# Attention and feed-forward on eight cores: loads of x before the weights, the first row maxima in other projections, two pairs of PSUM banks in stage 0, and eight value products moved to stage 1

## Chip, cores and metric

The kernel runs on all 8 cores of one Trainium2 chip. Each core works on one sequence of the batch (2048 tokens of 1024 channels) with a full copy of the weights; the cores exchange nothing. The metric is the device time of the slowest core in microseconds (us), compared by medians of repeated runs.

## What is computed

```python
def _L0_attn_ref(x, Wq1, Wk1, Wq2, Wk2, Wv, Wo, bo):      # H = 16, R1 = 4, R2 = 8
    q1 = (x @ Wq1.T).reshape(b, n, H, R1); k1 = (x @ Wk1.T).reshape(b, n, H, R1)
    q2 = (x @ Wq2.T).reshape(b, n, H, R2); k2 = (x @ Wk2.T).reshape(b, n, H, R2)
    v = (x @ Wv.T).reshape(b, n, H, HEAD_DIM)
    logits = einsum(q1, k1) * einsum(q2, k2) * SCALE      # causal mask, then softmax
    return einsum(softmax(logits), v) @ Wo.T + bo
x = x + attn(layernorm(x))
x = x + ffn(layernorm(x))      # silu(x @ wg.T) * (x @ wu.T), then @ wd.T; hidden 3072
```

The product of the two score matrices of a head is one product over 4 x 8 = 32 rows, so a head's queries and keys are expanded to 32 rows, with a 33rd row that carries the negated row maximum on the query side and one on the key side. Two heads share a tile of 128 partitions, at rows 0 to 32 and 64 to 96.

## The kernel before

A core cuts its 2048 tokens into four chunks `c` of 512 tokens. All of it lies channels by tokens.

**Projections.** Per chunk: x is loaded in two halves of 1 MB (L438), cast to bf16 (`cast`, L542; for chunk 0 L1026) and squared (L874); `stats1` forms mean and mean square with 16 matmuls (L618, L621) in banks 0 and 1; VectorE takes the variance (`variance`, L987), ScalarE the reciprocal root (`rstd_first`), and `normalise` writes `xn` in eight pieces (L998 for chunk 0 only, L1000). `project(c)` forms three products of eight matmuls each into banks 4, 5 and 6 (L633); of these, the first waits for each of the eight pieces. Then follow 16 steps `j`: `expand(c, j)` (L646 to L650) into banks 4 to 7, a ScalarE copy (L905, L908), a VectorE multiply (L1040, L1042) into `Q33` or `K33`; and beside it `values(c, j)`, the value products, into banks 2 and 3 (L666). PE's order is `project(c)`, `stats1(c + 1)`, then the 16 steps. In chunk 3 only half of the values are formed here, and each of the steps 0 to 7 also has one round of maxima.

**A round of maxima** (`maxima`, L682, with four mask matmuls at L696 where it lies on the diagonal) scores 128 queries of a head pair against up to 512 keys, in two PSUM banks; VectorE reduces it to row maxima (`reduce_round`, L1009). Head pair group `G` = 8c + p has 4(c + 1) rounds. With the last, L1017 writes the negated maxima; SP turns them with a transposing DMA (`max_turn`, L466) and copies them into row 33 of the queries (`max_rows`, L472, L473). `scores` of a group waits for this. All rounds of the stages use one pair of banks, `A_PS` (banks 2 and 3), so before each round PE waits for the reduction of the round before:

```python
if na > 0:
    e.wait_ge(a_red, na)
```

**Stages.** Stage `c` does attention for chunk c, 8 groups of NK = 4(c + 1) slots, one slot for 128 keys. The order of PE in a slot is written out by hand: `scores` into banks 0 and 1 (L730, and masks), the slot's first round of maxima, `weigh` of the slot before (L749), fill units, a second round if one is due, more fill units. ScalarE takes the exponentials (L928) and after a group copies the weighed sums (L937); SP moves their denominators into columns (L481, L482), VectorE inverts them in the group's successor's last slot (L1057, L1061), a fill unit `rb` spreads them (L779, four matmuls) and VectorE multiplies them in (L1076, L1077). SP's order per group is `max_turn(G+1)`, `sums_to_columns(G-1)`, `max_rows(G+1)`, a load of the residual.

**Fill units.** `SECTIONS[n]` is the list of other PE work spread evenly over the slots of stage n. One unit is one matmul, or nothing. Section 0 holds six `rb` and the last four value products of chunk 3 (`val`, eight matmuls each, L766, two units per slot in the last 16 slots). Section 1 holds, for chunk 0, the output projection (`wo`, L790), the second layernorm, the gate and up products (L812) and part of the down products (L824). `rest` and the units of `apply` are empty units: they only give the layernorm's chain (GpSimd L558, VectorE L1093) time. Fill work uses banks 6 and 7 in turn. `done_in` places the evictions of ScalarE and VectorE in the same slots.

**Loads at the start.** SP issues the two small constants, both halves of chunk 0's x, the three expansion matrices, both halves of chunk 1's x, masks and bias, then chunks 2 and 3. GpSimd's queue issues the three projection weights (L532) at once, and the value weights (L535) when the second half of chunk 0's x has landed; both cast float32 to bf16 on the way.

## Time and profile before

| | us |
|---|---|
| median of 3 runs | 1212.84 |
| lowest, highest | 1211.41, 1235.88 |
| profiled execution, its own time | 1211.92 |
| its span (slowest core, core 1) | 1210.4 |
| spans of the eight cores | 1201.1 to 1210.4 |

Times inside the trace are counted from the start of core 1's span. The profiled execution's own time is 1.5 us above its span, which is what lies around the span. The projections last until about 170.9, stage 0 from there to 244.5 us.

### The profile page before, as it was taken

To read this page: it belongs to the slowest core of one execution; us is meant where nothing else is said; L and a number is where in the kernel's file an instruction comes from. 1 tells how busy PE (TensorE), PEld (TensorE's weight loads), DVE (VectorE), ACT (ScalarE), POOL (GpSimd) and SP (SyncE) were. 2 spreads that over 40 slices of the span, in tenths; PEclk is the share of its full clock that TensorE was granted. 3 is DMA by queue.
4 is the path that set the end of the run, shared out by engine and by line. 5 is a ranking of instruction groups with operands and counts; after the bars stand their busy time and mean duration, and the time that the engine had idled before them with its cause. 6 is when DMAs were issued, how large, how long until landed. Compare 5 with 4: busy or idle time off the path is not lost.

```text
span 1210.4 us, 20236 instructions; the slowest of 8 cores (1201.1 to 1210.4 us)
## 1 busy us (share of the span) xinstructions
PE 1090.6 (90%) x6240; PEld 439.4 (36%) x6240; DVE 637.0 (53%) x821; ACT 550.1 (45%) x732; POOL 433.2 (36%) x567
## 2 busy tenths in 40 slices
PE   2888878798999998988999999999999999989998
PEld 0333334333333333333333333333333333434343
DVE  2455666778555445765565556776666511441111
ACT  3455554444544432534555543555556555223310
POOL 1234500014544532143454432233333331266651
PEclk9799985987999999889999999999999999999999
DMA  8510241132788789755776874522222243444454
GB/s 213 124 70 1 38 81 32 31 63 47 127 122 135 122 139 188 137 98 123 134 145 125 213 167 133 106 88 89 72 81 80 74 155 114 131 148 144 144 157 122
DMA packets 70918, 136.51 MB, mean 113 GB/s; under 512 B 23264, under 2 KB 23392, under 8 KB 70560
## 3 DMA queue, kind: packets, MB, share of 16 engines
q0 software_dynamic: 41232, 107.77, 42.0%
q1 hardware_dynamic: 29584, 27.45, 7.6%
q8 instruction: 56, 0.92, 0.3%
q14 instruction: 46, 0.38, 0.1%
HBM read 142.32 MB, written 29.36 MB: 142 GB/s over the span
## 4 chain that ended last, share of the span: by engine, by line
PE 72%; DVE 12%; issue 7%; ACT 5%; DMA 3%; POOL 1%; SPq 0%; DVEq 0%; ACTq 0%; POOLq 0%
PE ps L812 26%; PE ps L824 10%; PE ps L749 10%; PE ps L730 7%; PE ps L682 5%; DVE mpart L1009 5%; PE ps L790 4%; PE ps L666 2%; PE ps L633 2%; ACT Pt L928 1%; DMA xf<-xT 1%; PE ps L696 1%; PE ps L801 1%; DVE xn L1000 1%; DVE actg L1098 1%
## 5 line engine op out<-in xcount | busy, mean ns | idle before, releaser
L1009 DVE TENSOR_REDUCE mpart<-ps 128x2 f32<-128x1024 f32 (+2 forms) x320 | 340.6, 1064 | 222.8 <-PE ps L682 136.0
L928 ACT ACTIVATE Pt<-ps 128x1024 bf16<-128x1024 f32 (+1 forms) x320 | 286.4, 895 | 291.5 <-PE ps L730 175.9
L812 PE MATMUL ps<-xn,ring 128*128 128x512 bf16 x1536 | 370.8, 381 | 25.8 <-DVE actg L1098 18.2
L812 PEld LDWEIGHTS ps<-xn,ring 128*128 128x128 bf16 x1536 | 145.7, 98 | 212.4 <-issue 55.3
L594 POOL DMA_DIRECT2D ring<-wscr x187 | 103.2, 552 | 300.2 <-PE ps L812 138.1
L824 PE MATMUL ps<-h,ring 128*128 128x512 bf16 x768 | 182.2, 382 | 1.8 <-DVE resid L1102 1.6
L749 PE MATMUL ps<-Pt,VO 128*128 128x512 bf16 (+3 forms) x640 | 181.8, 368 | 0.0
L682 PE MATMUL ps<-K,Q 33*128 33x512 bf16 (+3 forms) x640 | 118.2, 363 | 33.4 <-DVE mpart L1009 31.9
L1098 DVE SCALAR_TENSOR_TENSOR actg<-th,ps 128x512 f32<-128x512 f32 x96 | 65.8, 685 | 123.0 <-ACT th L966 122.7
L730 PE MATMUL ps<-Q,K 33*128 33x512 bf16 (+3 forms) x640 | 119.4, 369 | 10.1 <-ACT Pt L928 8.1
L563 POOL TENSOR_TENSOR h<-actg,cen 128x512 bf16<-128x512 f32 x96 | 122.6, 1278 | 3.4 <-ACT cen L963 1.8
L824 PEld LDWEIGHTS ps<-h,ring 128*128 128x128 bf16 x768 | 74.0, 98 | 89.9 <-issue 7.9
L963 ACT ACTIVATE cen<-ps 128x512 f32<-128x512 f32 x96 | 57.4, 598 | 75.8 <-PE ps L812 75.6
L966 ACT ACTIVATE th<-ps 128x512 f32<-128x512 f32 x96 | 57.4, 598 | 72.6 <-PE ps L812 72.3
L730 PEld LDWEIGHTS ps<-Q,K 33*128 33x128 bf16 x640 | 31.7, 93 | 146.8 <-issue 146.8
L596 POOL DMA_DIRECT2D ring<-wgT x40 | 23.0, 575 | 149.9 <-PE ps L790 110.5
L790 PE MATMUL ps<-attn,ring 128*128 128x512 bf16 x256 | 64.1, 394 | 2.7 <-DVE resid L1081 2.4
L749 PEld LDWEIGHTS ps<-Pt,VO 128*128 128x128 bf16 x640 | 39.5, 99 | 73.3 <-issue 61.5
L1102 DVE TENSOR_TENSOR resid<-resid,ps 128x512 f32<-128x512 f32 x32 | 21.9, 684 | 77.3 <-PE ps L824 77.3
L696 PE MATMUL ps<-maskrhs_sb,masklhs_sb 64*128 64x64 bf16 x1024 | 61.4, 199 | 0.0
L666 PE MATMUL ps<-wv,xn 128*128 128x512 bf16 x224 | 58.7, 379 | 0.0
L696 PEld LDWEIGHTS ps<-maskrhs_sb,masklhs_sb 64*128 64x128 bf16 x1024 | 51.2, 101 | 19.4 <-issue 3.5
(77 smaller groups left out, 859.9 us busy)
## 6 DMA issues: line engine op xcount, KB each, us to landing
ring<-wscr POOLq DMA_DIRECT2D x187, 256.0 KB, 3.2
wscr<-ring POOLq DMA_DIRECT2D x80, 256.0 KB, 5.6
ring<-wgT POOLq DMA_DIRECT2D x40, 256.0 KB, 5.2
ring<-wuT POOLq DMA_DIRECT2D x40, 256.0 KB, 5.2
ring<-wdT POOLq DMA_DIRECT2D x40, 256.0 KB, 5.2
xf<-xT SPq DMA_DIRECT2D x8, 1024.0 KB, 10.8
resid<-xT SPq DMA_DIRECT2D x32, 256.0 KB, 7.1
out<-resid SPq DMA_DIRECT2D x32, 256.0 KB, 3.9
```

Source lines behind the costliest of these rows:

```text
L563: e.tensor_mul(h[m], act_g[m % 2], cen[m % 2]).then_inc(h_mul, 1)
L594: e.dma_start(out=ring[slot], in_=wscr[k // 2][:, k % 2, :]).then_inc(ld_ring[slot], 16)
L666: mm = e.matmul(bank(2 + u % 2), xn[c % 2][:, k * 512 + t * 128:k * 512 + (t + 1) * 128], wv_sb[half][:, k * 512:(k + 1) * 512], start=(k ...
L682: mm = e.matmul(to[:, hh * 512:hh * 512 + wd], Q33[c][p][p0:p0 + 33, qt * 128:(qt + 1) * 128], K33[p][p0:p0 + 33, rd * 512:rd * 512 + wd], ...
L696: mm = e.matmul(to[:, c0:c0 + 64], masklhs_sb[r, m0:m0 + 128], maskrhs_sb[r, kind * 64:kind * 64 + 64], start=False, stop=(half == 1))
L730: mm = e.matmul(S_PS[:, hh * 512 + off:(hh + 1) * 512], K33[p][p0:p0 + 33, i * 128:(i + 1) * 128], Q33[c][p][p0:p0 + 33, off:512], start=T ...
L749: mm = e.matmul(PV[:, hh * 512 + off:(hh + 1) * 512], VO[:, v0:v0 + 128], Pt[n % 2][:, hh * 512 + off:(hh + 1) * 512], start=(i == 0), sto ...
L790: mm = e.matmul(fb, ring[t % RING][:, k * 128:(k + 1) * 128], attn[k], start=(k == 0), stop=(k == 7))
L812: mm = e.matmul(fb, ring[t % RING][:, k * 128:(k + 1) * 128], xn2[k], start=(k == 0), stop=(k == 7))
L824: mm = e.matmul(fb, ring[t % RING][:, k * 128:(k + 1) * 128], h[8 * j + k], start=(j == 0 and k == 0), stop=(j == 2 and k == 7))
L928: e.activation(Pt[n % 2].rearrange("p (a t) -> p a t", a=2)[:, :, off:512], S_PS.rearrange("p (a t) -> p a t", a=2)[:, :, off:512], AF.Exp ...
L1009: e.reduce_max(mpart[G % 2].rearrange("p (a x) -> p a x", a=2)[:, :, qt * 4 + rd:qt * 4 + rd + 1], frm.rearrange("p (a t) -> p a t", a=2)[ ...
```

## The change

1. GpSimd waits for the first half of chunk 0's x before it issues the projection weights.
2. `project` forms products 0 and 1 together, piece by piece, and then product 2.
3. The first eight rounds of maxima leave chunk 3's steps 0 to 7. Four are put into chunk 1 and four into chunk 2, at steps 4, 5, 14 and 15, in banks 0 and 1 as before. PE first waits there for the variance that reads bank 1, and `stats1(3)` waits for the fourth reduction.
4. In stage 0, rounds and `rb` take banks 2 and 3, and banks 6 and 7, in turn; each waits for the reader of the user before the last one. The first two banks that stage 1's fill work takes wait for all rounds of stage 0.
5. The four `val` leave section 0 and go into section 1 between the `apply` entries, in place of empty units. Section 1 keeps its number of units, 685, and has 32 matmuls more.

```diff
+A_STEPS = (4, 5, 14, 15)
 def base_section(n):
     else:
-        s += [("rest", c, 21, 0, 16)]
-        s += [("apply", c, kt, 0, 6) for kt in range(8)]
+        s += [("val", 3, u, 8, 8) for u in (4, 5)]
+        s += [("apply", c, kt, 0, 4) for kt in (0, 1)] + [("val", 3, 6, 8, 8)]
+        s += [("apply", c, kt, 0, 4) for kt in (2, 3)] + [("val", 3, 7, 8, 8)]
+        s += [("apply", c, kt, 0, 4) for kt in (4, 5, 6, 7)]
-    SHARE0.append(SHARE0[-1] + (1 if _n >= 8 and _n % 4 == 0 else 0) + (2 if _n >= NS[0] - 4 * len(V_LATER) else 0))
+    SHARE0.append(SHARE0[-1] + (1 if _n >= 8 and _n % 4 == 0 else 0))
 def section0():
+    return [("rb", 0, m, 4, 1) for m in range(6)]
+A0_USERS = []
+_na = 8
+for _n in range(NS[0]):
+    for _ in slot_rounds(0, _n // 4, _n % 4):
+        A0_USERS.append(("round", _na))
+        _na += 1
+    for (_kind, _c, _m) in done_in(0, _n):
+        A0_USERS.append(("rb", _c, _m))
...
+    def round_banks(na):
+        if na < 8:
+            return S_PS
+        if ("round", na) in A0_NO and A0_NO["round", na] % 2 == 1:
+            return bank(6, 2)
+        return A_PS
+    def wait_round_read(e, na, user):
+        i = A0_NO.get(user)
+        if i is None:
+            if na > 0:
+                e.wait_ge(a_red, na)
+        elif i >= 2:
+            before = A0_USERS[i - 2]
+            if before[0] == "round":
+                e.wait_ge(a_red, before[1] + 1)
+            else:
+                wait_bank_read(e, before)
 # GpSimd
+            e.wait_ge(ld_x[0], 16)
             for i, name in enumerate(("wqkT", "wq2T", "wk2T")):
 # TensorE, stats1
+                if c == 3:
+                    e.wait_ge(a_red, 4)
 # TensorE, project
-                for n in range(3):
+                for ns in ((0, 1), (2,)):
                     for k in range(8):
+                        for n in ns:
 # TensorE, steps of the projections
-                if c == 3:
+                if c == 1:
                     e.wait_ge(ld_mask, 48)
-                    if c == 3 and j < 8:
-                        maxima(j // 4, j % 4, na, S_PS)
+                    if c in (1, 2) and j in A_STEPS:
+                        e.wait_ge(p_var, c + 2)
+                        maxima(na // 4, na % 4, na)
 # TensorE, fill_units
+                            if key in A0_NO:
+                                wait_round_read(e, 0, key)
+                            elif k >= 2:
                                 e.wait_ge(f_free[k % 2], k // 2)
+                                if k < len(SECTIONS[0]) + 2:
+                                    e.wait_ge(a_red, N_ROUNDS0)
 # VectorE, steps of the projections: reduce_round follows the multiply and, at step 3, the variance
-                    if c == 3 and j < 8:
+                    if c in (1, 2) and j in A_STEPS:
```

## Rows read from the trace of the kernel before

**Rows 1.** The page: busy time of two engines, and the granted clock in 40 slices.

```profile
PE 1090.6 (90%) x6240; PEld 439.4 (36%) x6240; DVE 637.0 (53%) x821; ACT 550.1 (45%) x732; POOL 433.2 (36%) x567
PEclk9799985987999999889999999999999999999999
```

**Rows 2.** DMA issues of 0 to 150 us: KB each, median us to landing.

```profile
wqk<-wk2T POOLq DMA_DIRECT2D x1, 256.0 KB, 12.5
```

**Rows 3.** Stretches of the start: length, busy us (x) per engine, PEclk, DMA share, GB/s.

```profile
4.00:14.00 10.00, 0.00 (x0) 0.00 (x0) 0.14 (x1) 0.17 (x1) 0.00 (x0) 1.00 0.95 198
...
19.00:24.00 5.00, 3.62 (x9) 1.02 (x8) 0.59 (x1) 1.86 (x3) 1.27 (x3) 1.00 1.06 341
24.00:40.00 16.00, 5.69 (x11) 1.38 (x12) 11.13 (x17) 3.67 (x6) 1.87 (x1) 0.60 0.93 173
```

**Rows 4.** Timeline, 0 to 49 us: start, length, engine, line, operation [idle before <-releaser].

```profile
13.86 1.23 DVE L1026 CAST xb<-xf 128x2048 bf16<-128x2048 f32 x1 [11.85 <-DMA xf<-xT]
...
15.23 1.86 PE L618 MATMUL ps<-xb,avg_sb 128*128 128x512 bf16 x4 [15.23 <-DVE xb L1026]
...
18.36 1.23 DVE L1026 CAST xb<-xf 128x2048 bf16<-128x2048 f32 x1 [3.28 <-DMA xf<-xT]
...
27.79 0.69 DVE L1000 TENSOR_TENSOR xn<-xf,rstd 128x512 bf16<-128x512 f32 x1
...
38.41 6.69 PE L633 MATMUL ps<-xn,wqk 128*128 128x512 bf16 x17 [0.81 <-DVE xn L1000]
...
40.01 1.89 POOL L542 CAST xb<-xf 128x2048 bf16<-128x2048 f32 x1 [14.14 <-DMA xf<-xT]
...
50.98 0.38 PE L646 MATMUL ps<-qk,Eq_sb 128*128 128x512 bf16 x1
```

**Rows 5.** Timeline of chunk 2's steps, and a reduction of chunk 3's.

```profile
124.14 0.68 DVE L987 TENSOR_TENSOR rstd<-ps,rstd 128x512 f32<-128x512 f32 x1
...
124.36 0.38 PE L649 MATMUL ps<-qk,Ek_sb 128*128 128x512 bf16 x1
...
140.63 0.75 DVE L1042 SCALAR_TENSOR_TENSOR K<-ps,cells_sb,exsc 128x512 bf16<-128x512 f32 x1 [0.37 <-ACT exsc L908]
...
141.63 5.34 PE L633 MATMUL ps<-xn,wqk 128*128 128x512 bf16 x24 [0.81 <-DVE K L1042]
...
152.27 0.96 DVE L1009 TENSOR_REDUCE mpart<-ps 128x2 f32<-128x768 f32 x1
```

**Rows 6.** Two stretches of chunk 3's steps, the first with the eight rounds.

```profile
147.81:161.27 13.46, 11.52 (x84) 4.77 (x85) 11.28 (x17) 6.64 (x11) 2.42 (x5) 1.00 1.08 182
161.27:169.98 8.71, 6.97 (x29) 2.28 (x27) 6.16 (x10) 5.76 (x10) 0.00 (x0) 1.00 0.11 20
```

**Rows 7.** Stage 0 whole, then groups 0, 1, 3, 4 and 7, by the start of scores.

```profile
170.85:244.51 73.66, 58.52 (x518) 27.78 (x520) 48.07 (x73) 31.06 (x42) 0.00 (x0) 0.72 0.13 33
...
170.85:178.58 7.73, 5.17 (x60) 2.58 (x61) 3.47 (x5) 2.82 (x4) 0.00 (x0) 0.70 0.10 34
178.58:186.51 7.93, 6.83 (x68) 3.10 (x65) 4.22 (x8) 3.72 (x5) 0.00 (x0) 0.50 0.15 39
...
195.51:205.02 9.51, 7.94 (x72) 3.86 (x70) 6.27 (x11) 3.84 (x5) 0.00 (x0) 0.50 0.13 35
205.02:216.02 11.00, 8.98 (x76) 4.32 (x74) 6.70 (x12) 3.84 (x5) 0.00 (x0) 0.71 0.11 27
...
235.16:244.51 9.35, 6.84 (x67) 3.34 (x68) 7.21 (x10) 4.33 (x6) 0.00 (x0) 1.00 0.12 29
```

**Rows 8.** Waits in stage 0, 170.8 to 246 us: us in total, times, longest.

```profile
PE ps L682 <- DVE mpart L1009: 13.4, 20, 1.1
```

**Rows 9.** Timeline of SP's queue in the group from 178.58 us.

```profile
183.51 0.62 SPq L473 DMA_DIRECT2D Q<-mrow  x1
```

**Rows 10.** Stage 1's stretch of empty units.

```profile
283.18:298.40 15.22, 10.02 (x64) 3.32 (x64) 12.75 (x16) 7.11 (x9) 6.72 (x6) 0.61 0.02 4
```

**Rows 11.** Timeline of that stretch.

```profile
286.15 0.29 PE L730 MATMUL ps<-Q,K 33*128 33x256 bf16 x2 [1.82 <-ACT Pt L928]
```

More of the change, by code:

```diff
@@ L200, in section, with share, done_in @@
     return out + [("rb", G // 8, G % 8, 4, 1) for G in due]
-SECTIONS = [section(n) for n in range(NCH + 1)]
+def share(c, n):
+    if c == 0:
+        return SHARE0[n]
+    total = sum(u for (_, _, _, _, u) in SECTIONS[c])
+    return total * n // NS[c]
+def done_in(c, n, late=0):
+    if c == NCH:
+        return [(kind, cc, m) for (kind, cc, m, _, _) in SECTIONS[c]]
+    out, at = [], 0
+    rstd_at = 0
+    for g, (kind, cc, m, _, u) in enumerate(SECTIONS[c]):
+        at += u
+        alone = kind in ("gate", "up") and m < 23 and SECTIONS[c][g + 1][0] != "rb"
+        end = at + (late if alone else 0)
+        if kind == "rstd":
+            rstd_at = at
+        elif kind == "apply" and cc > 0:
+            end = rstd_at + 8 + 8 * m
+        if share(c, n) < end <= share(c, n + 1) or (n == 0 and end == 0) or (n == NS[c] - 1 and end > share(c, n + 1)):
+            out.append((kind, cc, m))
+    return out
+SECTIONS = [section(n) for n in range(NCH + 1)]
+A0_USERS = []
[6 more added lines that the diff above has]
+        A0_USERS.append(("rb", _c, _m))
+N_ROUNDS0 = _na
+A0_NO = {user: i for i, user in enumerate(A0_USERS)}
 BANK_NO = {}
@@ L844, in _ @@
                         if rounds:
-                            maxima(*rounds[0], na, A_PS)
+                            maxima(*rounds[0], na)
                             na += 1
```

62 lines of the change are left out of this document (20 added, 42 removed).

## The prediction

> **What bounds the kernel now.** I read the page first: TensorE is busy for 90% of the span, and the granted clock is low in the second slice and in slices 7 and 8 [rows 1]. From stage 1 on the slices are nearly all full, so the places to win are the projections and stage 0, up to 244.5 us. There I read the timeline, then the busy times by stretch, then the waits.
>
> At the start all hangs on DMA. From 4 us on the 16 engines are busy with a share of 0.93 to 1.06 until 40 us [rows 3]. The halves of chunk 0's x land just before 13.86 and 18.36, the second half of chunk 1's x just before 40.01 [rows 4]. The reader should see that the same queue runs at 341 GB/s once the projection weights are through, and at 198 or 173 while a casting load runs beside it [rows 3].
>
> In chunk 3 the eight steps with rounds take 13.46 us, the rest of the loop 8.71, and VectorE is busy for 11.28 of the 13.46 [rows 6]: copy, multiply and reduction follow one another.
>
> In stage 0 a group of four slots takes 7.7 to 11.0 us, 73.7 us in all eight [rows 7]. TensorE is idle (length less busy) for 15.1 us of them, 1.1 to 2.6 us in each group, and 13.4 us of waits are those of a round for the reduction before it [rows 8]. But in groups 1 to 3 the granted clock is 0.50, that is 1.2 GHz, and TensorE is busy for 6.8 us of 7.9 in group 1 and 7.9 of 9.5 in group 3. It is the second bound, close behind the first. The clock comes back in groups 4 to 7, the ones that hold the value matmuls.
>
> **1. x ahead of the weights, and products 0 and 1 together.** Alone on the engines x can flow at the 341 GB/s of the row instead of 198: 1.05 MB in 3.1 us. Counted from 4.2 us, the halves land near 7.5 and 10.6 instead of 13.8 and 18.3. The statistics' 16 matmuls are then bound by TensorE (1.86 us for a piece of four [rows 4], so 0.427 us each behind the first) rather than by the second half, so 0.7 us of the 7.7 is lost: the first piece of xn comes at about 21 instead of 27.79, the last at 31. The projection weights are issued near 8 instead of near 2; with the 12.5 us that the last of them took [rows 2] it lands near 21, ten us before product 2 asks for it, and the first two earlier, so they are covered, barely for product 1. Together, products 0 and 1 cost 2 x 0.427 = 0.85 us of each 1.4 us piece, so after the last piece 9 matmuls remain instead of 17: 3.4 us less, on the path if nothing else is.
>
> Something else is. The bytes are the same, the engines were already full, so the last load still lands near 40. It is chunk 1's second half, and `stats1(1)` stands ahead of the expansion on TensorE. Its cast takes 1.89 us [rows 4], so its last eight matmuls start near 41.9. TensorE has then stood idle for some us; the row of 24 to 40 us shows a granted clock of 0.60 after such idle time, and the dense run from 38.41 came back to full clock after about 6 us. So I take eight matmuls and two steps (14 matmuls) at 0.427 us: 41.9 + 3.4 + 5.1 = 50.4 less the overlap of an earlier rise, about 48, where step 2 now starts at 50.98 [rows 4]. Gain 3 us. Bounds: 0.6 us if the clock stays low all through that stretch, 6 us if chunk 1's x lands earlier, the projection's own gain of 7 + 3.4 us being the cap.
>
> The Trainium skill, "DMA: Bandwidth & Descriptors", section "Issuing engines are not separate DMA queues", says that transfers of all issuing engines end up on the same 16 engines and interleave. The trace agrees with it, with the share of 0.93 to 1.06. By that rule the weights only pass their turn to x, and the end of the whole queue near 40 us stays; without it the sum for this part would be about 10 us instead of 3.
>
> **2. Rounds moved from chunk 3 to chunks 1 and 2.** Chunk 3's first eight steps then run like its last: 8.7 us instead of 13.46, less 0 to 0.5 for the start. Gain 4.7 us. In chunks 1 and 2, step 4's round waits for the variance, which ends at 124.14 + 0.68 [rows 5], while TensorE is ready for step 5 at 124.36 [rows 5]: 0.5 us of wait and some 0.3 of work, with steps 5 to 15 queued behind on TensorE and ScalarE's root of the next chunk among those who wait for them. Step 5's round adds 0.3 more; a part is given back since VectorE has some slack. At step 14 the reduction of 384 keys (0.96 us [rows 5]) stands ahead of the last multiply, which starts at 140.63 after an idle 0.37 [rows 5]: 0.6 us later, and `project` waits for it. Step 15's reduction lies beside the projection. Together 1.4 us per chunk (0.7 to 2), 2.8 for both. The wait for the masks moves to chunk 1, when they have long landed. SP's turning of these maxima is no longer at the edge of stage 0. Net gain 1.9 us (0.5 to 3.5).
>
> In chunks 1 to 3 the new order of `project` costs nothing: its 24 matmuls are the same (5.34 us [rows 5], 0.216 each behind the first), and ScalarE's first two evictions fit beside the third product's 1.7 us.
>
> **3. Stage 0, two pairs of banks and no value matmuls.** These have to be counted together. For each group three floors stand. VectorE: busy 3.5 and 4.2 us in groups 0 and 1, then rising from 6.3 in group 3 to 6.7 in group 4 and 7.2 in group 7 [rows 7], and about 0.3 to 0.5 us of unhidden semaphores. SP: in the group from 178.58 the second row of maxima goes out at 183.51 [rows 9], behind the denominators and so behind the copy of the weighed sums; if it lands some 2 us later (an estimate, bounded by the next scores at 186.51), that is 7.0 us after the group's start. The next group's scores cannot start sooner. TensorE: at 1.2 GHz the rows give 6.8 (group 1) and 7.9 (group 3, with `rb`; group 2 is like it). For groups 4 and 5 without value matmuls I take 7.9 as well. Group 7 (and 6, like it) is busy for 6.8 at full clock, of which 8 x 0.216 = 1.7 are value matmuls; the 5.1 left would be at most 10.2 at half clock; I take 8.2, an estimate nearest to group 3's 7.9, with a little for wider rounds.
>
> Which clock? The value matmuls were the dense work. In group 0, which starts at full clock and has none, the clock fell. With the stalls gone the groups hold 5.1 us of work at full clock, and the floors above keep them at 7 us or more, so much idle time stays at that clock. So I expect stage 0 to be at 1.2 GHz for most of its length, with TensorE the bound: groups of 6.3, 7.2, 8.0, 8.2, 8.2, 8.2, 8.5 and 8.5 us, 63.1 together. Gain 10.6 us, 10.5 in the sum. At the low end, if each turn still loses half of its idle time, 5 us; at the high end 16, below.
>
> The wait before `rb` is new: behind it on TensorE stand the next scores. Its turn was read by the round before the last, which is reduced by then; six of them, nothing each. The wait of stage 1's first two banks for all rounds is met when `rb` of slot 32 comes, one slot after the last round; at most 1.2 us, one reduction.
>
> **4. 32 matmuls in stage 1.** They go to the stretch from 283.18 to 298.40, where TensorE is idle for 5.2 of 15.2 us and the clock is 0.61 [rows 10]. At full clock they are 32 x 0.216 = 6.9 us. Two things pay for them: the idle time, 1.82 us of it the wait for the exponential behind the layernorm's root [rows 11], and the clock, since what runs there at 1.2 GHz (the last 11 us) would run at 2.4 if the added work keeps it up: 10.0 us of busy time become about 7. That makes 13.9 us of TensorE work in a stretch of 15.2, with VectorE busy for 12.75. I take 1.5 us for imperfect overlap. Bounds: 0, and 8.5 us if the clock still falls (10.0 + 32 x 0.427 = 23.7 against 15.2). The four ScalarE evictions (0.60 each) are covered, ScalarE being busy for 7.1 of 15.2. The first gate product, at the end of this stretch, waits for `apply`, whose places move by less than a slot.
>
> **Sum.** 3 + 1.9 + 10.5 - 1.5 = 13.9 us. Against the profiled execution, 1211.9 - 13.9 = 1198.0. The median of the runs shown is 0.9 us higher, so 1198 to 1199; I say 1198. A difference of less than 2% (24 us) is about what a measurement of this kernel can't tell from no change.
>
> **Rivals.**
>
> A, 59%: as above, 1190 to 1205.
>
> B, the clock stays up in stage 0 (13%). The stalls fed the low clock as much as the other way round; without them it may hold 2.4 GHz. For: group 7 kept 1.00 with 2.5 us idle. Against: it held value matmuls. Then VectorE and SP bound: 6.0, 7.1, 7.1, 7.1, 7.2, 7.4, 7.6 and 7.7 us, 57.2, a gain of 16.5. With 5 us at the start and 1 in stage 1 the time is 1211.9 - 5 - 1.9 - 16.5 + 1 = 1189.5, 1184 at the edge.
>
> C, the second pair of banks gives little (21%). The round's wait is where TensorE happens to stand; with it gone, SP's rows of maxima, ScalarE's exponential or a low clock take it. Stage 0 then wins about 5 us, mostly the value matmuls taken out of groups 4 to 7, and it comes to 1211.9 - 3 - 1.9 - 5 + 3 = 1205, up to 1209. By that, nearly all idle time in [rows 7] would stay.
> The Trainium skill, "TensorE: Matmul & The Clock Gate", section "HAM oscillation — how this bites in real kernels", reports a kernel in which double-buffering PSUM gave no further gain once its loop kept TensorE warm. Here the waits of 13.4 us speak against that rule; the clock of 0.50 speaks for it.
>
> D, slower (7%). One mechanism: the value matmuls held the clock up where they were and don't where they go. All of stage 0 runs at 1.2 GHz with groups as long as group 3 now, 9.5 (group 2 keeps its 9.0), and 10.2 for the last two with wider rounds: 7.7 + 7.9 + 9.0 + 3 x 9.5 + 2 x 10.2 = 73.5, no gain; and stage 1 pays the full 8.5 us. With 0.6 us from the start and 1.9 from the rounds, 1211.9 + 8.5 - 2.5 = 1218. It decides where the granted clock of 283 to 298 us stays near 0.6 and the idle time of stage 0 is not cut by half.
>
> **Numbers.** The range runs from B's better half to C's upper end, 1188 to 1209, which leaves D and the edge of B out, under 2 in 10. Faster by over 2% (below 1188.6) needs B with all bounds at their good ends: 0.08. Slower by over 2% (above 1237) is more than D gives: 0.01. Within 2%: 0.91.
>
> **What would show it.** Chunk 0's second half lands near 10 to 12 us, chunk 1's last half still near 38 to 40, step 2 of chunk 0 near 48. Chunk 3's steps take about 17.5 us in place of 22.2. Stage 0 lasts about 63 us, the waits of L682 for L1009 shrink from 13.4 to under 4 us, the granted clock there is mostly 0.50. The stretch of empty units in stage 1 is 15 to 18 us with a clock near 1. The prediction is wrong if chunk 1's x lands far from 40, if the clock in stage 0 is high, or if a different stretch beyond 300 us changes by more than 2 us.

## The result, and the profile after

| | before | after |
|---|---|---|
| median of 5 runs on the same chip | 1212.84 us | 1199.96 us |
| profiled execution | 1211.9 us | 1199.96 us |
| span of the cores in it | 1201.1 to 1210.4 us | 1189.8 to 1198.4 us |
| mean granted clock | 0.958 to 0.965 | 0.954 to 0.959 |

The ratio of the times is 0.9892, with an interval of 0.9877 to 0.9906: the kernel is 1.1% faster. The forecast was 1198.0 us with a range of 1188 to 1209. Two of the five runs of each program were disturbed, the cores of one die at a lower clock (1224 to 1339 us): they count in these medians, and in no ratio.

The lines of the new program have other numbers: the scores of a round are L726 (L682 before), its reduction L1060 (L1009), `rb` L829, the second scores L775. The page of the changed kernel, as in [rows 1]:

```profile
PE 1079.5 (90%) x6121; PEld 437.1 (36%) x6240; DVE 639.4 (53%) x821; ACT 548.9 (46%) x732; POOL 432.7 (36%) x567
...
PEclk8899985599999998999999999999999999999999
```

The busy share of TensorE is unchanged and its clock is a little lower over the whole. The time was not won by a faster engine, then. The page averages over the whole span, so I compared the start of the same instruction in both programs, on each of the 8 cores, and took the median of the cores (us from the start of the span):

```
                          before    after   difference of the part
chunk 0's expansion starts  46.46   42.97    -3.49
project(1) starts           72.57   69.08     0.00
project(2) starts          107.31  106.52    +2.70
project(3) starts          139.71  140.63    +1.71
stage 0 starts             168.92  165.38    -4.46
stage 1 starts             242.39  228.86    -9.99
  its slot 12              279.84  267.08    +0.77
  its slot 20              303.10  290.43    +0.09
  end of span             1207.35 1193.70    -0.98
```

The last line is made up of +0.2 us up to stage 2 and -1.2 us over the 740 us behind it. That last part is spread: from the start of stage 2 to the end single cores take 739 to 746 us in both programs. The two lines of stage 1 are soft: by the medians of each core's own lengths they are +1.4 and +0.5. So all that was won was won before stage 1: 3.5 us at the start, nothing in the steps of chunks 1 to 3 together, 10 us in stage 0.

**The start.** Timeline of the changed kernel (core 0, the slowest), for [rows 4]:

```profile
9.38 1.23 DVE L1077 CAST xb<-xf 128x2048 bf16<-128x2048 f32 x1 [7.36 <-DMA xf<-xT]
...
13.25 1.23 DVE L1077 CAST xb<-xf 128x2048 bf16<-128x2048 f32 x1 [2.65 <-DMA xf<-xT]
...
21.09 0.69 DVE L1050 TENSOR_TENSOR xn<-xf,rstd 128x512 bf16<-128x512 f32 x1
...
33.40 3.26 PE L676 MATMUL ps<-xn,wqk 128*128 128x512 bf16 x10 [0.38 <-DVE xn L1050]
...
39.04 1.90 POOL L580 CAST xb<-xf 128x2048 bf16<-128x2048 f32 x1 [9.93 <-DMA xf<-xT]
...
47.08 0.38 PE L690 MATMUL ps<-qk,Eq_sb 128*128 128x512 bf16 x1
```

Chunk 0's halves are there at 9.4 and 13.2 us instead of 13.9 and 18.4, the first piece of `xn` 6.7 us earlier and the last product done 8.4 us earlier (36.66 against 45.10). But the last half of chunk 1's x is cast at 39.04 instead of 40.01, and step 2 starts at 47.08 instead of 50.98. The reader should follow this one load: of the 8.4 us won in front of it, 3.9 are left behind it. Two stretches of the start, as in [rows 3], show the DMA engines full in both (a share of 0.93 and 0.98). From 4 to 8 us x moves alone, at 222 GB/s and not at the 341 that I had taken for it, so its halves came 2 to 3 us later than the 7.5 and 10.6 of the forecast:

```profile
4.00:8.00 4.00, 0.00 (x0) 0.00 (x0) 0.00 (x0) 0.00 (x0) 0.00 (x0) 1.00 0.93 222
...
24.00:39.00 15.00, 10.38 (x29) 2.58 (x28) 8.73 (x11) 1.91 (x1) 2.07 (x1) 0.62 0.98 201
```

**Chunk 3's steps**, which held the eight rounds in [rows 6], last 18.6 us on the core shown, up to the start of stage 0. The 22.2 us of [rows 6] stop 0.9 us ahead of it (169.98 against 170.85), so the length to compare is 23.0 us before, and 4.5 us are gone; the forecast of 17.5 for 22.2 stands beside 17.7:

```profile
147.95:166.52 18.57, 15.62 (x62) 5.26 (x65) 11.51 (x16) 12.17 (x20) 1.62 (x4) 1.00 0.75 135
```

**Stage 0.** Stretches by group, as in [rows 7] (groups 0, 1, 4, 5 and 7, then the whole stage), and the waits in it, for [rows 8] (us in total, times, longest):

```profile
166.52:173.13 6.61, 5.46 (x62) 2.53 (x64) 2.65 (x4) 2.82 (x4) 0.00 (x0) 0.65 0.13 40
173.13:180.23 7.10, 6.26 (x67) 3.01 (x66) 4.67 (x9) 3.73 (x5) 0.00 (x0) 0.50 0.10 21
...
195.80:204.31 8.51, 7.12 (x68) 3.33 (x67) 6.21 (x11) 3.73 (x5) 0.00 (x0) 0.50 0.18 44
204.31:213.34 9.03, 7.10 (x60) 3.08 (x58) 6.73 (x11) 3.73 (x5) 0.00 (x0) 0.50 0.14 36
...
221.81:229.92 8.11, 7.37 (x60) 3.10 (x58) 6.59 (x8) 3.73 (x5) 0.00 (x0) 0.50 0.12 32
166.52:229.92 63.40, 55.06 (x480) 24.97 (x488) 46.55 (x70) 28.92 (x39) 0.00 (x0) 0.52 0.15 39
```

```profile
PE ps L829 <- DVE mpart L1060: 3.9, 4, 1.6
PE ps L775 <- ACT Pt L978: 1.8, 3, 1.1
```

TensorE is busy for 55.1 of 63.4 us, at a mean clock of 0.52 (0.50 in groups 1 to 7 on every core); before it was busy for 58.5 of 73.7. So 8.3 us of idle time are left of 15.1. The wait of a round for the reduction before it (13.4 us before) is no longer among the longest. In group 1 SP sends the second row of maxima out at 178.02, 4.9 us after the group's start, as in [rows 9], and the next scores start at 180.23:

```profile
178.02 0.62 SPq L509 DMA_DIRECT2D Q<-mrow  x1
```

What came up in its place is a wait of `rb`, which did not exist before. Its place in the timeline:

```profile
205.05 0.20 DVE L1108 RECIPROCAL dinv<-dcol 128x8 f32<-128x8 f32 x1
...
205.43 0.43 DVE L1112 CAST dexp<-dinv 128x512 bf16<-128x512 f32 x1 [0.17 <-DVE dinv L1108]
205.77 1.55 DVE L1060 TENSOR_REDUCE mpart<-ps 128x2 f32<-128x1024 f32 x2
207.24 1.01 PE L829 MATMUL ps<-ident_sb,dexp 128*128 128x128 bf16 x4 [1.59 <-DVE mpart L1060]
```

The bank that `rb` takes belongs to the round before the last, and the reduction of that round, the first of the two at 205.77, was queued behind the inversion of the denominators on VectorE. It is the work ahead of a reduction in its queue, not its own length, that makes the wait.

**Stage 1.** The first round of slot 32, and the stretch of empty units with 32 more matmuls (slots 12 to 20 of stage 1), for [rows 10]:

```profile
232.37 0.61 PE L726 MATMUL ps<-K,Q 33*128 33x512 bf16 x2 [1.83 <-DVE mpart L1060]
```

The same round in the kernel before (core 0) waited for half as long:

```profile
243.34 0.61 PE L682 MATMUL ps<-K,Q 33*128 33x512 bf16 x2 [0.87 <-DVE mpart L1009]
```

The first two slots of stage 1 take 6.1 us on every core of the changed kernel and 4.9 on seven cores before. And the stretch:

```profile
268.23:291.57 23.34, 19.99 (x137) 8.49 (x140) 18.52 (x23) 12.71 (x17) 10.86 (x9) 1.00 0.03 6
```

Its eight slots take 23.35 us and took 23.26 before, by their starts in the table above (22.8 by the median of each core's own length); the clock in it went from 0.71 to 1.00. The added matmuls were paid for by idle time and by the clock, as forecast.

### The profile page after: what moved, and what is told of

The parts are those of the page before. It is cut to its first block, busy times and chain, and to the rows that moved or that the text cites. A ratio compares the mean times of both kernels' runs of the same rounds, so it can differ in the third digit from the quotient of the medians.

```text
span 1198.4 us, 20129 instructions; the slowest of 8 cores (1189.8 to 1198.4 us)
## 1 busy us (share of the span) xinstructions
PE 1079.5 (90%) x6121; PEld 437.1 (36%) x6240; DVE 639.4 (53%) x821; ACT 548.9 (46%) x732; POOL 432.7 (36%) x567
## 4 chain that ended last, share of the span: by engine, by line
PE 70%; DVE 10%; issue 7%; DMA 5%; ACT 5%; POOL 1%; SPq 1%; DVEq 0%; ACTq 0%; POOLq 0%
PE ps L862 25%; PE ps L874 10%; PE ps L794 10%; PE ps L775 7%; PE ps L726 5%; DVE mpart L1060 4%; PE ps L840 3%; DMA xf<-xT 3%; PE ps L710 2%; ACT Pt L978 2%; PE ps L676 1%; PE ps L740 1%; PE ps L851 1%; DVE actg L1149 1%; DVE K L1093 1%
## 5 line engine op out<-in xcount | busy, mean ns | idle before, releaser
L1060 DVE TENSOR_REDUCE mpart<-ps 128x2 f32<-128x1024 f32 (+2 forms) x320 | 340.1, 1064 | 213.8 <-PE ps L726 133.0
L862 PE MATMUL ps<-xn,ring 128*128 128x512 bf16 x1497 | 365.8, 380 | 28.8 <-DVE actg L1149 18.9
L874 PE MATMUL ps<-h,ring 128*128 128x512 bf16 x747 | 179.0, 381 | 3.2 <-DVE resid L1153 1.7
L794 PE MATMUL ps<-Pt,VO 128*128 128x512 bf16 (+3 forms) x601 | 174.0, 368 | 6.9 <-issue 6.5
L726 PE MATMUL ps<-K,Q 33*128 33x512 bf16 (+3 forms) x640 | 120.5, 371 | 21.1 <-DVE mpart L1060 19.2
L775 PE MATMUL ps<-Q,K 33*128 33x512 bf16 (+3 forms) x640 | 120.3, 372 | 8.1 <-ACT Pt L978 6.1
L775 PEld LDWEIGHTS ps<-Q,K 33*128 33x128 bf16 x640 | 31.7, 94 | 145.6 <-issue 145.6
L840 PE MATMUL ps<-attn,ring 128*128 128x512 bf16 x249 | 63.3, 395 | 4.0 <-DVE resid L1132 3.0
L794 PEld LDWEIGHTS ps<-Pt,VO 128*128 128x128 bf16 x640 | 39.2, 99 | 73.7 <-issue 62.1
```

What stands on the lines that cost most here:

```text
L726: mm = e.matmul(to[:, hh * 512:hh * 512 + wd], Q33[c][p][p0:p0 + 33, qt * 128:(qt + 1) * 128], K33[p][p0:p0 + 33, rd * 512:rd * 512 + wd], ...
L775: mm = e.matmul(S_PS[:, hh * 512 + off:(hh + 1) * 512], K33[p][p0:p0 + 33, i * 128:(i + 1) * 128], Q33[c][p][p0:p0 + 33, off:512], start=T ...
L794: mm = e.matmul(PV[:, hh * 512 + off:(hh + 1) * 512], VO[:, v0:v0 + 128], Pt[n % 2][:, hh * 512 + off:(hh + 1) * 512], start=(i == 0), sto ...
L840: mm = e.matmul(fb, ring[t % RING][:, k * 128:(k + 1) * 128], attn[k], start=(k == 0), stop=(k == 7))
L862: mm = e.matmul(fb, ring[t % RING][:, k * 128:(k + 1) * 128], xn2[k], start=(k == 0), stop=(k == 7))
L874: mm = e.matmul(fb, ring[t % RING][:, k * 128:(k + 1) * 128], h[8 * j + k], start=(j == 0 and k == 0), stop=(j == 2 and k == 7))
```

## The experiments

All are the changed kernel with one thing edited unless said otherwise. "Stage 0 starts" and the like are again medians of the eight cores in the profiled execution. Each comparison is with the kernel before, on the same chip.

**1. `one_pair`: stage 0's rounds all in the first pair of banks.**

```diff
-        if key in A0_NO:
-            return bank(2 if A0_NO[key] % 2 == 0 else 6)
...
-        if ("round", na) in A0_NO and A0_NO["round", na] % 2 == 1:
-            return bank(6, 2)
...
-        i = A0_NO.get(user)
+        i = None
```

> The changed kernel with one part undone: all rounds of stage 0 in banks 2 and 3 again, rb in banks 6 and 7. The value products stay in stage 1. Theory 1 (the second pair of banks is what wins in stage 0): the waits of a round for the reduction before it come back, 10 us or more, stage 0 takes about 68 to 70 us instead of 63.4, and the kernel is some 6 us slower than the changed one, about 1206 us. Theory 2 (rival C: taking 32 value matmuls out of stage 0 is what wins, the waits were only where TensorE stood): stage 0 stays near 64 to 65 us and the time near 1200.

Measured: 1211.47 us, ratio 0.999 (0.9977 to 1.0003). Stage 0 takes 75.3 us, more than the 73.5 of before. Whole stage 0 on one core, and the first of its waits (round for reduction, the old wait):

```profile
165.55:240.80 75.25, 60.24 (x486) 27.34 (x488) 48.08 (x72) 29.60 (x39) 0.00 (x0) 0.51 0.13 33
```

```profile
PE ps L722 <- DVE mpart L1054: 11.3, 18, 1.1
```

With the value matmuls gone, the second pair of banks is worth 11.8 us of stage 0: without it the change gains nothing that can be told from zero. Taking the value matmuls out with one pair left the stage 1.8 us longer than before, though it held 32 matmuls less: the clock of groups 4 to 7 was 0.71 to 1.00 in the kernel before (medians of the cores) and is 0.50 here on six of the eight cores, with 0.67 in group 7 of the other two. That is the mechanism of rival D at work; in the changed kernel the second pair outweighs it.

The Trainium skill, "TensorE: Matmul & The Clock Gate", section "HAM oscillation — how this bites in real kernels", reports a kernel in which double-buffering PSUM gave no further gain. That kernel's loop kept TensorE warm, and this stage has a granted clock of 0.50. Here the second pair gave 11.8 us of 75, so the case differs: the wait between two rounds lay on the path.

**2. `vals_stage0`: the value matmuls back in groups 4 to 7 of stage 0, both pairs kept.**

```diff
+        if m >= 2:
+            s.append(("val", 3, m + 2, 8, 8))
...
-        s += [("val", 3, u, 8, 8) for u in (4, 5)]
...
```

> The changed kernel with the four value products back in stage 0, eight matmuls in the third slot of groups 4 to 7, in turn with the rounds on the two pairs of banks; section 1 has its empty units again. Theory 1 (TensorE is the bound in stage 0 and has room in stage 1's layernorm): groups 4 to 7 gain 1.7 to 3.4 us each, stage 0 takes 70 us or so, stage 1's layernorm stretch is no shorter than in the changed kernel, and the kernel is about 6 us slower than it. Theory 2 (the dense value matmuls hold the clock up): the granted clock of groups 4 to 7 is 0.8 to 1 instead of 0.50, the groups are hardly longer, and the time is within 2 us of the changed kernel.

Measured: 1206.33 us, ratio 0.9947 (0.9928 to 0.9967); stage 0 takes 69.0 us. Group 5 and the whole stage on one core, and its first wait (`rb` again):

```profile
207.20:217.81 10.61, 7.87 (x69) 3.48 (x68) 6.68 (x11) 4.23 (x6) 0.00 (x0) 0.84 0.12 28
...
166.84:236.40 69.56, 59.73 (x519) 26.77 (x520) 45.95 (x70) 30.93 (x43) 0.00 (x0) 0.68 0.16 35
```

```profile
PE ps L831 <- DVE mpart L1062: 5.3, 4, 1.9
```

With two pairs, taking the value matmuls out is worth 5.5 us in stage 0, though the clock with them in is higher (0.57, 0.83, 0.83 and 1.00 in groups 4 to 7 against 0.50). Taking them out thus has opposite signs in stage 0: +1.8 us with one pair, -5.5 with two. The two comparisons are not quite the same move: here eight value matmuls stand in one slot and take a turn at the two pairs, in the kernel before two stand in each slot of the second half, in banks that no round uses. What that placing is worth was not tried. The second pair alone, in this form, gives 4.4 us of stage 0, and both edits together 10.

**3. `dense_one` and `dense_stage0`: one or two more matmuls of 512 columns in each of the 40 rounds.** They compute nothing that is used. They fill TensorE to see what bounds the stage.

```diff
+                if 8 <= na < N_ROUNDS0:
+                    for t in range(1):          # 2 in dense_stage0
+                        e.matmul(to[:, (t % 2) * 512:(t % 2 + 1) * 512],
+                                 VO[:, t * 129:t * 129 + 128], K33[p][:, 0:512], start=True, stop=True)
```

> The changed kernel with two more matmuls of 512 columns ahead of each round of stage 0, 80 in all, written to the round's banks and then overwritten by it; they compute nothing that is used. Theory 1 (the low clock of stage 0 comes from its thin matmuls, and half a clock is what makes TensorE the bound): the granted clock rises to 0.9 or more for most of the stage, the 80 matmuls cost 17 us at 2.4 GHz but the rest is twice as fast, and stage 0 stays within 3 us of 63.4. Theory 2 (the clock is set by something else and stays at 0.50): the 80 matmuls cost 34 us, stage 0 takes 90 us or more.

> The changed kernel with one matmul of 512 columns, computing nothing that is used, ahead of each round of stage 0, 40 in all (the run with two of them had the clock at 1.00 from group 1 on, and groups 2 to 7 took 48.8 us in place of 49.8). Theory 1 (TensorE at half clock is the bound in groups 2 to 7, and the clock needs only some denser work): the clock is at 1.00 again, TensorE has 1.1 us less to do per group, and groups 2 to 7 take about 47 us, the whole stage 62 to 63. Theory 2 (at full clock VectorE with its inversions and the rb behind them bounds, not TensorE): groups 2 to 7 stay at 48 to 49 us. Theory 3: one is too few, the clock falls to 0.50 in some groups, and they take 9 us and more.

Measured: one more, 1219.98 us, ratio 1.0047 (1.0028 to 1.0065), stage 0 81.7 us; two more, 1202.75 us, ratio 0.9926 (0.9901 to 0.9951), stage 0 66.1 us. Stage 0 of `dense_one`, then of `dense_stage0`:

```profile
165.31:246.66 81.35, 80.03 (x527) 30.27 (x528) 47.41 (x71) 29.62 (x39) 0.00 (x0) 0.52 0.11 30
```

```profile
166.19:232.27 66.08, 61.01 (x568) 25.02 (x568) 46.88 (x71) 29.43 (x39) 0.00 (x0) 0.95 0.15 37
```

With one more, TensorE is busy for 80.0 of 81.4 us at 0.52 and the stage is 18.2 us longer: the 40 x 0.427 = 17.1 us of work at 1.2 GHz are all on the path, and none of them went into the 8.3 us of idle time. That is what a stage bound by TensorE at half clock would do, as the sum assumed. It is not a proof by itself, as each added matmul also holds back the round behind it and so that round's reduction. On core 5 the clock came up in groups 6 and 7 (0.68 and 1.00), and the stage took 76.4 us there. With two more the clock is 1.00 from group 1 on, on four of the eight cores, and the stage takes 65.6 us there, by the medians of the starts 2.6 us longer than without. On the other four the clock is low for a part of it, and it takes 66.8 to 73.5 us. What stage 0 would take at full clock with nothing added (rival B's 57 us) no run shows: the 7.3 to 8.7 us of groups 1 to 7 here hold 2.2 us of added work each (10 x 0.216).

**4. `rb_later`: the copies `rb` one slot later.**

```diff
-    SHARE0.append(SHARE0[-1] + (1 if _n >= 8 and _n % 4 == 0 else 0))
+    SHARE0.append(SHARE0[-1] + (1 if _n >= 8 and _n % 4 == 1 else 0))
```

> The changed kernel with each rb of stage 0 one slot later (slots 9, 13, ... 29 instead of 8, 12, ... 28). In the changed kernel rb waits for the reduction of the last round of the group before, which on VectorE stands behind the inversion: 3.9 us of TensorE waits in four of six. Theory 1 (these waits are on the path): the wait goes to near 0, groups 4 and 5 shrink from 8.5 and 9.0 to about 8.0 us, stage 0 is 2 to 4 us shorter, about 60.5 us. Theory 2 (VectorE's chain is the bound there, TensorE would wait for it in the next round anyway): the wait moves to the rounds and stage 0 stays at 63 to 63.5 us.

Measured: 1198.97 us, ratio 0.9892 (0.9872 to 0.9911); stage 0 takes 63.3 us against 63.5. Its waits in stage 0 on one core:

```profile
PE ps L775 <- ACT Pt L978: 5.1, 8, 1.1
PE ps L726 <- DVE mpart L1060: 2.7, 4, 1.8
...
PE ps L829 <- DVE mpart L1060: 0.9, 2, 0.5
```

The wait fell from 3.9 to 0.9 us (0.7 to 1.2 on the other cores) and nothing was won: the next scores wait for the exponential, 5.1 us where it was 1.8, and a round waits for a reduction. So the wait of `rb` that I had put at nothing is real, and taking it away wins nothing.

**5. `rounds_chunk3`: the eight early rounds back in chunk 3's steps.**

```diff
-                    if c in (1, 2) and j in A_STEPS:
+                    if c == 3 and j < 8:
```

> The changed kernel with the eight early rounds of maxima back in chunk 3's steps 0 to 7. From the trace of the changed kernel: chunk 1's steps took 2.7 us more than before, chunk 2's 1.7, chunk 3's 4.5 less, no gain in sum. Theory 1 (a round costs about 0.55 us wherever it stands beside a full loop): stage 0 starts within 0.5 us of the changed kernel's (165.4 us, median of the cores) and the time is within 1.5 us of 1199. Theory 2 (my recorded price, a net gain of 1.9 us from the move): stage 0 starts near 167.3 and the time is near 1201.

Measured: 1200.4 us, ratio 0.9917 (0.9901 to 0.9932). project(2) starts 2.8 us earlier than in the changed kernel, project(3) 4.6 us earlier, stage 0 at 165.30 instead of 165.38. This part of the change is worth nothing that can be measured. The two ratios (0.9917 and 0.9892) come from different chips; on this run's own chip `project_old`, which has the rounds where the change puts them, took 1200.0 us (0.9911).

**6. `weights_first` and `project_old`: each half of the first part alone.**

```diff
-            e.wait_ge(ld_x[0], 16)          # weights_first: the projection weights ahead of x again
...
-                for ns in ((0, 1), (2,)):
+                for ns in ((0,), (1,), (2,)):   # project_old: products one after the other
```

> The changed kernel with the wait of GpSimd for the first half of x taken out, so that the projection weights are loaded at once; products 0 and 1 stay together. Theory 1 (the last half of chunk 1's x, which lands near 39 either way, bounds the start, and the joint products alone bring TensorE down to it): the first expansion comes at 43 to 43.8 us (43.0 in the changed kernel, 46.5 before), the time within 1 us of the changed kernel. Theory 2 (x ahead is what brings the 3.5 us): the first expansion comes at 45.5 to 46.5 us.

> The changed kernel with the three products of a projection formed one after the other again; x stays ahead of the weights. Theory 1 (as for the run with the weights first: chunk 1's x bounds): TensorE is through with the projection of chunk 0 near 39 us, before the cast of chunk 1's last half, and the first expansion comes at 43 to 44 us. Theory 2 (the joint products bring the gain): the first expansion comes near 46 us. In chunks 1 to 3 the order makes no difference in either.

Measured: `weights_first` 1199.58 us at the fastest, ratio 0.9921 (0.9869 to 0.9974), too wide to tell it from the change; `project_old` 1200.0 us, ratio 0.9911 (0.9895 to 0.9926). Chunk 0's expansion starts at 43.65 and 42.74 us, against 42.97 with both and 46.46 with neither. Chunk 1's last half is cast at the same moment in both:

```profile
38.57 1.89 POOL L578 CAST xb<-xf 128x2048 bf16<-128x2048 f32 x1 [13.54 <-DMA xf<-xT]
```

```profile
39.02 1.89 POOL L580 CAST xb<-xf 128x2048 bf16<-128x2048 f32 x1 [14.58 <-DMA xf<-xT]
```

Either half alone brings 2.8 or 3.7 us; together they bring 3.5. Nine programs whose start is that of the changed kernel have the expansion at 42.6 to 43.5 us, so differences of half a us say nothing. The two are ways to the same bound. With one of them TensorE leaves chunk 0's products at 38 to 41 us, about when the last half of x has been cast, and the first expansion comes 3.3 to 4.0 us later; with both it leaves at 36 to 38 us, waits for that half, and the expansion comes 4.6 to 7.9 us later.

**7. `wv_behind_x1`: the value weights wait for chunk 1's x.**

```diff
-            e.wait_ge(ld_x[1], 16)
+            e.wait_ge(ld_x[3], 16)
```

> The changed kernel with the two loads of the value weights issued only when the last half of chunk 1's x has landed (now: when chunk 0's second half has). In the changed kernel that half lands near 39 us with either order of the other loads, and everything that was tried ahead of it gained nothing beyond that. Theory 1 (the value weights' bytes pass ahead of it, and it is what bounds the start): it lands near 20 to 25 us, TensorE goes on from chunk 0's projection to the statistics without a stop, the first expansion comes near 38 us instead of 43; the value weights land by 40 and may cost a wait in the first values. Gain 2 to 5 us at the start of stage 0. Theory 2 (the value weights themselves then come late and bound): values wait until 40 us or more, stage 0 starts within 1 us of 165.4 or later.

Measured: 1199.33 us, ratio 0.9893 (0.9872 to 0.9915). The last half of x is there near 27 us on the core shown (26 to 30 on the eight), 12 us earlier, and chunk 0's expansion starts at 43.15, no earlier than 42.97:

```profile
27.41 1.06 POOL L573 DMA_DIRECT2D wv<-wvT  x2 [15.91 <-DMA xf<-xT]
28.24 4.51 DVE L1048 TENSOR_TENSOR xf<-xf,mean 128x512 f32<-128x512 f32 x1
28.45 3.75 POOL L580 CAST xb<-xf 128x2048 bf16<-128x2048 f32 x2
33.69 1.01 PE L676 MATMUL ps<-xn,wqk 128*128 128x512 bf16 x2 [4.21 <-DVE xn L1050]
```

Neither of my theories had this. GpSimd now casts both halves of chunk 1's x in the middle of chunk 0's normalization, and one subtraction of VectorE takes 4.51 us beside them where it takes 0.69 alone; TensorE stands for 4.21 us behind it. The Trainium skill, "SBUF — State Buffer", section "Terms", says that VectorE and GpSimd share a port pair which one of them holds for its whole instruction while the other stands; the trace agrees with it, 0.69 to 4.51 us beside 3.75 us of casts. It is so on every core: from the first to the last of the eight pieces of `xn` VectorE takes 13.0 to 13.8 us here, up to 11.5 in the changed kernel, and 9.8 where no cast lies beside them. The same pair stands in the changed kernel, smaller: a cast from 27.04 to 29.11 us and the subtraction beside it, 2.38 us long.

```profile
27.04 2.07 POOL L580 CAST xb<-xf 128x2048 bf16<-128x2048 f32 x1 [11.92 <-DMA xf<-xT]
```

```profile
27.29 2.38 DVE L1048 TENSOR_TENSOR xf<-xf,mean 128x512 f32<-128x512 f32 x1
```

**8. `rounds_project`: the eight early rounds ahead of and between the products of `project`.**

```diff
+A_BEFORE = {1: 0, 2: 3, 3: 5}
...
+                    maxima(A_BEFORE[c] // 4, A_BEFORE[c] % 4, A_BEFORE[c])      # ahead of the first product
...
+                    if c > 0 and ns[0] == 0:
+                        r = A_BEFORE[c] + 1
+                        maxima(r // 4, r % 4, r)                                # behind products 0 and 1
```

One round stays at step 5 of chunk 1, and one comes behind product 2 of chunk 3.

> The changed kernel with the eight early rounds at other places: one ahead of the projections of chunks 1, 2 and 3, where TensorE waits for the last multiply for about 1.2 us and VectorE then has nothing to do; one behind products 0 and 1 of each of these; one behind product 2 of chunk 3; one at step 5 of chunk 1. Theory 1 (a round costs what it takes of an engine that bounds: in the steps that is VectorE and ScalarE's chain, beside the projection only TensorE's 0.2 to 0.4 us, and ahead of it nothing): the eight cost about 1.5 us in place of 4.4, stage 0 starts near 162.5 us, the time is 2 to 3 us less, about 1196. Theory 2 (the cost is TensorE's own work and its waits, the same at any place): stage 0 starts at 165 or later.

Stage 0 starts at 161.88 us, 3.5 us earlier than in the changed kernel, and the two shortest executions took 1196.8 and 1197.0 us. The same kernel, run more often:

> The same kernel as the run rounds_project, with more rounds, beside the run best on the same chip. By its profile stage 0 starts at 161.9 us, 3.5 us ahead of the changed kernel, and nothing behind it is different: about 1196.5 us, a ratio of 0.987 to the kernel before.

Measured: 1197.34 us, ratio 0.9879 (0.9858 to 0.99). The timeline around project(1):

```profile
67.92 0.23 PE L731 MATMUL ps<-K,Q 33*128 33x128 bf16 x2
69.15 3.61 PE L676 MATMUL ps<-xn,wqk 128*128 128x512 bf16 x16 [0.94 <-DVE K L1098]
...
72.69 0.28 PE L731 MATMUL ps<-K,Q 33*128 33x256 bf16 x2
```

The round issued at 67.92 fills a time in which TensorE waits for `K` anyway, and its reduction lies beside the 3.61 us of products.

**9. `best`: the rounds of 8, the value weights of 7, and GpSimd's casts of chunk 1 held until chunk 0 is normalized.**

```diff
+            e.wait_ge(p_app, 8)            # ahead of the casts of chunk 1's x
```

> The changed kernel with three edits: the eight early rounds of maxima at the places of the run rounds_project; the value weights loaded behind chunk 1's x, as in the run wv_behind_x1; and GpSimd's casts of chunk 1 only after chunk 0's last piece of xn. In the run wv_behind_x1 the last half of chunk 1's x landed at 27 us, but VectorE's subtraction of 0.69 us then took 4.51, beside GpSimd's casts of 3.75 us, and TensorE waited 4.2 us for it. Theory 1 (the two engines' use of one path to memory was what took the gain back): the subtraction is 0.69 us again, xn is complete at 31.5 us, the casts run to 35.5, the first expansion comes at 38 to 39.5 us instead of 43.0, stage 0 starts near 158 and the time is near 1192. Theory 2 (the value weights, which then land near 40 us, bound the first values): the first expansion comes early, but chunk 0's steps stop at the values, chunk 1's projection starts at 68 us or later as now, and the time is near 1196.

Measured: **1193.86 us, ratio 0.985 (0.9834 to 0.9866)**. Chunk 0's expansion starts at 39.31 us, stage 0 at 158.46.

```profile
29.95 0.69 DVE L1054 TENSOR_TENSOR xf<-xf,mean 128x512 f32<-128x512 f32 x1
31.69 3.73 POOL L580 CAST xb<-xf 128x2048 bf16<-128x2048 f32 x2 [4.08 <-DVE xn L1056]
39.80 1.03 PE L716 MATMUL ps<-wv,xn 128*128 128x512 bf16 x4
```

The subtraction is back at 0.69 us and the casts wait 4.08 us for the last `xn`. By the starts, 3.7 of the 6.9 us won over the changed kernel come from the start and 3.2 from the rounds. The interval lies below that of the change (0.9877 to 0.9906). Here all cores take 9.8 us for the eight pieces of `xn`. Holding the casts back without moving the value weights was not tried.

## Why the prediction was right or wrong

The sum was 13.9 us; 13.65 us were found by the medians of the cores, 11.9 by the two profiled executions, whose slowest cores set them, and 12.9 by the medians of the runs. By term:

| term | forecast | measured | shown by |
|---|---|---|---|
| 1. the start | -3 (-6 to -0.6) | -3.5 | `weights_first`, `project_old`, `wv_behind_x1` |
| 2. rounds out of chunk 3, into chunks 1 and 2 | -1.9 (-3.5 to -0.5) | -0.05 | `rounds_chunk3`, `rounds_project` |
| 3. stage 0 | -10.5 (-16 to -5) | -10.0 | `one_pair`, `vals_stage0`, `dense_one` |
| 4. value matmuls in the stretch of stage 1 | +1.5 (0 to +8.5) | +0.1 | the clock of the stretch, 0.71 to 1.00 |
| not in the sum: stage 1's first 12 slots | 0 (to +1.2) | +0.8 | only the rows of slot 32 |

**1. The start was right in mechanism and near in size.** The load behind all others is what binds: chunk 1's last half came at 39 as forecast, whether x or the weights went first. The clock was back at 1.00 from 36 to 42 us, and at 0.66 in the five us behind. I had not seen that the two edits are two ways to one bound; I had given neither a price of its own. Nor had I seen the next bound right behind it: with the load 12 us earlier the start won nothing until the casts were held back (`wv_behind_x1`, `best`). Two steps of the working were wrong. The row with 341 GB/s was no row of x without a casting load: GpSimd had issued the value weights at 18.81 us, ahead of its 19 to 24 us, and x alone moved at 222. And the sum for step 2 speaks of 14 matmuls where two steps hold 12, which is what its 5.1 us are (12 x 0.427). Of the page's slices, 8 is not low (0.9); 9 and 10 are (0.8 and 0.7). No term used that.

By the Trainium skill, "DMA: Bandwidth & Descriptors", section "Issuing engines are not separate DMA queues", transfers of all issuing engines interleave on the same 16 engines. The trace agrees: weights and x traded turns, and the end of the queue stayed within 0.5 us (38.57 against 39.04).

**2. The step that failed: the price of the rounds in chunk 1.** The forecast was "1.4 us per chunk (0.7 to 2)". By the starts, chunk 1 paid 2.7 and chunk 2 paid 1.7, 4.4 in place of 2.8, and chunk 3 gave back 4.5 in place of 4.7. The price was taken from chunk 2's timeline alone and carried to chunk 1. For chunk 2 it holds: by each core's own lengths seven of the eight cores pay 1.35 us (33.73 us against 32.38), and all pay 2.7 in chunk 1. The changed kernel's own rows show the two places in chunk 1:

```profile
85.49 0.68 DVE L1037 TENSOR_TENSOR rstd<-ps,rstd 128x512 f32<-128x512 f32 x1
86.31 0.23 PE L726 MATMUL ps<-K,Q 33*128 33x128 bf16 x2 [0.45 <-DVE rstd L1037]
...
105.57 0.69 DVE L1091 TENSOR_TENSOR Q<-exsc,ps 128x512 bf16<-128x512 bf16 x1 [1.63 <-ACT exsc L955]
106.18 0.95 DVE L1060 TENSOR_REDUCE mpart<-ps 128x2 f32<-128x768 f32 x1
107.27 0.39 PE L726 MATMUL ps<-K,Q 33*128 33x512 bf16 x2 [1.76 <-DVE mpart L1060]
108.04 5.34 PE L676 MATMUL ps<-xn,wqk 128*128 128x512 bf16 x24 [0.31 <-DVE K L1093]
```

The wait for the variance is 0.45 us, as forecast (0.5). The other end of the chunk is the miss: the last round waits 1.76 us for the reduction of the one before, which stands behind the last multiplies, and `project` waits behind that. I had priced the last multiply moving by 0.6 us and not the round itself waiting, on TensorE, for the reduction. The wait has a second effect, which nothing in the prediction had. TensorE is idle for most of the 3 us ahead of project(2), and on core 4 its granted clock then falls: it is 0.88 from 104 to 107 us, with TensorE busy for 0.9 us of the 3, and 0.55 from 107 to 110. The 24 products take 6.87 us there and 5.34 on core 3, where the clock stays at 1.00. Core 4, then core 3:

```profile
106.56 6.87 PE L676 MATMUL ps<-xn,wqk 128*128 128x512 bf16 x24 [0.31 <-DVE K L1093]
```

```profile
107.33 5.34 PE L676 MATMUL ps<-xn,wqk 128*128 128x512 bf16 x24 [0.31 <-DVE K L1093]
```

So core 4 pays 2.9 us in chunk 2 and not 1.35. In the changed kernel that is one core of eight, in `wv_behind_x1` six, in `rounds_project` and `best` none; it alone moves the median start of stage 0 by up to 1.7 us from run to run.

`rounds_project` shows that the place is at fault and not the rounds: put where TensorE waits for `K` in any case, the same eight let stage 0 start 3.5 us earlier. At those places they cost about 0.4 us in each of chunks 1 to 3. At the end of chunk 2 in the changed kernel the last round finds its bank reduced and waits for nothing, which fits the lower price:

```profile
140.92 0.39 PE L726 MATMUL ps<-K,Q 33*128 33x512 bf16 x2
```

Why VectorE's last multiplies come later in chunk 1 (1.63 us of waiting for ScalarE's exponential) was not tried.

**3. Stage 0.** The forecast lengths of the eight groups were 6.3, 7.2, 8.0, 8.2, 8.2, 8.2, 8.5 and 8.5 us; the medians are 6.7, 7.1, 7.6, 7.9, 8.5, 9.0, 8.5 and 8.1. The clock was 0.50 in groups 1 to 7 as forecast, and `dense_one` is what one would expect with TensorE at that clock as the bound. Wrong in it was "six of them, nothing each" for the wait before `rb`: four waited 3.9 us together, since the turn that I called reduced by then was still queued behind the inversion. `rb_later` shows that taking it away wins nothing, so the sum did not suffer. Rival C fell: by it nearly all idle time stays and stage 0 wins about 5 us, and 8.3 of 15.1 us stayed and 10 were won. Rival B's clock did not come up. Half of rival D's mechanism was real (`one_pair`: the clock falls to 0.50 where the value matmuls leave), but it decides only with the stalls left in.

**4. Stage 1.** The clock came up to 1.00 in the stretch, and the overlap was better than the 1.5 us I took off for it: by the starts the eight slots around [rows 10] are 0.1 us longer. By each core's own lengths they are 0.5 longer than before, and 0.7 longer than in `vals_stage0`, which has the old units there: still within half of the 1.5. The term next to it was mis-sized the other way: "at most 1.2 us, one reduction" was priced in words and left out of the sum. The first round of slot 32 waits 1.83 us for the reduction where it waited 0.87, since that reduction stands behind an inversion of the denominators, as that of `rb` did. The first two slots take 1.2 us more by it, and the first 12 slots 0.8 by the starts. `vals_stage0` has this wait too (2.38 us), so it does not come from the value matmuls having moved into stage 1. So misses of +1.9 (rounds), +0.5 (stage 0), +0.8 and +0.2 (stage 1) met others of -0.5 (start), -1.4 (this stretch) and -1.2 us (behind the start of stage 2, which is spread between cores and not an effect). That is why the total came out so near the forecast: a sum this good is partly luck.

## What to carry to other kernels

Price a wait by what stands ahead of its releaser in that engine's queue, not by the length of the releaser; and when a wait has gone, look for it in the next instruction before counting it as won. When two edits act on one bound, measure them one at a time and together: here the two at the start were the same 3.5 us, while the second pair of banks turned the removal of 32 matmuls from +1.8 us to -5.5. Small work is best put where the engine that must issue it is waiting for something else anyway, and not just where it is idle on average.

## What was not expected of the hardware

- A little more work on TensorE made this stage slower and more work made it faster than that: 40 added matmuls left the clock at 0.50 and cost 18.2 us, 80 had it at 1.00 for most of the stage and cost 2.6 (medians; one core of the first and four of the second went another way for a part of the stage).
- A float32 subtraction of 128x512 on VectorE took 4.51 us instead of 0.69 beside 3.75 us of casts on GpSimd. A load that arrives earlier can start the engine that slows its neighbour.
- The same wait of 1.76 us ahead of 24 products left the granted clock at 1.00 on seven cores of one run and took it to 0.55 for 3 us on the eighth; in another run six of eight cores took the longer time.
- The second half of chunk 1's x landed near 39 us beside the value weights and near 27 when they waited for it, and the value products then still waited for nothing (39.80 us in `best`).
